# Sandwich block on eight cores: attention rounds skewed, residual in one VectorE operation, weight conversions in other stages

## The edit

- Residual: x1 is now x + rstd * (attention output), in one VectorE operation that reads PSUM. The mean's part is a constant of a row, which the next layer norm takes out again; it is kept in `nma` and subtracted in the last inverse. ScalarE no longer writes the normalized tile.
- Skew: the first norm's transposes of batch 1 and the second norm run one round later, and VectorE takes the statistics of the next row tile right behind the norm of this one.
- The residual has four buffers instead of two, the normalized tile two instead of three, and its transposed form one instead of two. The store of the bf16 rows also moves a round later.
- The first attention product of a batch waits for each scaled tile of V instead of for all.
- The 48 weight conversions are issued in other stages:

| stage | before | after |
|---|---|---|
| values, batch 0 | 8 | 0 |
| product M of the weights | 0 | 3 |
| projection G, batch 0 | 0 | 6 |
| scores, batch 0 | 8 | 11 |
| rounds, batch 0 | 16 | 6 |
| values, batch 1 | 0 | 5 |
| projection G, batch 1 | 0 | 6 |
| scores, batch 1 | 8 | 11 |
| rounds, batch 1 | 8 | 0 |

```diff
-        xr = [RG[:, i * 1024:(i + 1) * 1024] for i in range(2)]
-        tb = [RG[:, 2048 + i * 1024:2048 + (i + 1) * 1024] for i in range(3)]
-        xfT = [RG[:, 5120 + i * 1024:5120 + (i + 1) * 1024] for i in range(2)]
+        xr = [RG[:, i * 1024:(i + 1) * 1024] for i in range(4)]
+        tb = [RG[:, 4096 + i * 1024:4096 + (i + 1) * 1024] for i in range(2)]
+        xfT = RG[:, 6144:7168]
...
+            q.wait_ge(v_r, TT)
+            for gti in (TT, TT + 1):
+                q.dma_start(out=xs(gti), in_=rows(x_in, gti)).then_inc(d_x1[gti % 2], 16)
+
+            def load_residual(i):
+                q.dma_start(out=xr[i % 4], in_=rows(x_in, i)).then_inc(d_xr[i % 4], 16)
+
+            def store_xn2(i):
+                q.wait_ge(g_xb, i + 1)
+                q.dma_start(out=rows(xn2d, i), in_=xn2b[i % 2]).then_inc(d_xns[i % 2], 16)
+
             for b in range(NB):
                 q.wait_ge(t_sc, (b + 1) * TT)
-                for kb in range(2):
-                    q.dma_start(out=xr[kb], in_=rows(x_in, b * TT + kb)).then_inc(d_xr[kb], 16)
-                if b == 0:
-                    q.wait_ge(v_r, TT)
-                    for gti in (TT, TT + 1):
-                        q.dma_start(out=xs(gti), in_=rows(x_in, gti)).then_inc(d_x1[gti % 2], 16)
+                for kb in range(4):
+                    load_residual(b * TT + kb)
                 for kb in range(TT):
                     i = b * TT + kb
                     q.wait_ge(v_x1, i + 1)
-                    q.dma_start(out=rows(x1d, i), in_=xr[kb % 2]).then_inc(d_x1s[kb % 2], 16)
+                    q.dma_start(out=rows(x1d, i), in_=xr[i % 4]).then_inc(d_x1s[i % 4], 16)
                     if b == 0 and kb + 2 < TT:
                         q.wait_ge(v_r, TT + kb + 1)
                         q.dma_start(out=xs(TT + kb + 2), in_=rows(x_in, TT + kb + 2)).then_inc(d_x1[kb % 2], 16)
-                    q.wait_ge(g_xb, i + 1)
-                    q.dma_start(out=rows(xn2d, i), in_=xn2b[kb % 2]).then_inc(d_xns[kb % 2], 16)
-                    if kb + 2 < TT:
-                        q.wait_ge(s_xn2, i + 1)
-                        q.wait_ge(d_x1s[kb % 2], 16 * (i // 2 + 1))
-                        q.dma_start(out=xr[kb % 2], in_=rows(x_in, i + 2)).then_inc(d_xr[kb % 2], 16)
+                    if kb >= 1:
+                        store_xn2(i - 1)
+                        if kb + 3 < TT:
+                            q.wait_ge(s_xn2, i)
+                            q.wait_ge(d_x1s[(i - 1) % 4], 16 * ((i - 1) // 4 + 1))
+                            load_residual(i + 3)
...
-            k = 0
-            for j in range(8):
-                g.wait_ge(t_V, 2 * j + 1)
-                convert(k)
-                k += 1
+            turns = iter(range(3 * NEXP))
+
+            def convert_next(ready, value):
+
+                g.wait_ge(ready, value)
+                convert(next(turns))
+
+            for j in (1, 6, 11):
+                convert_next(t_M, j)
             for b in range(NB):
-                for j in range(8):
-                    g.wait_ge(t_sc, b * TT + 2 * j + 1)
-                    convert(k)
-                    k += 1
+                if b == 1:
+                    for j in (1, 4, 7, 10, 13):
+                        convert_next(t_V, TT + j)
+                for j in (1, 6, 11, 16, 21, 26):
+                    convert_next(t_G, b * NCH * DS + j)
+                for j in (1, 2, 4, 5, 7, 8, 10, 11, 13, 14, 15):
+                    convert_next(t_sc, b * TT + j)
...
-                    g.tensor_copy(xn2b[kb % 2], tb[kb % 3]).then_inc(g_xb, 1)
-                    if k < 3 * NEXP:
-                        convert(k)
-                        k += 1
+                    g.tensor_copy(xn2b[kb % 2], tb[kb % 2]).then_inc(g_xb, 1)
+                    if b == 0 and kb in (1, 4, 7, 10, 13, 15):
+                        convert(next(turns))
+            assert next(turns, None) is None
...
             def attend(b, kb):
                 i = b * TT + kb
                 if kb == 0:
-                    t.wait_ge(v_vs, (b + 1) * TT)
-                    t.wait_ge(s_exp, (b + 1) * TT)
+                    t.wait_ge(s_exp, (b + 1) * TT - 1)
                 if kb >= 2:
-                    t.wait_ge(s_t, i - 1)
+                    t.wait_ge(v_x1, i - 1)
                 for qc in range(TT):
+                    if kb == 0:
+                        t.wait_ge(v_vs, b * TT + qc + 1)
...
-                    if b == 0:
-                        rows_T(TT + kb)
+                    if b == 0 and kb >= 1:
+                        rows_T(TT + kb - 1)
                     if kb >= 2:
                         gate_T(i - 2)
                     if kb >= 3:
                         gate_mm(i - 3)
+                if b == 0:
+                    rows_T(NT - 1)
...
-            def normalize(b, kb):
-                i = b * TT + kb
-                sd(2 + kb % 2, (v_sta, i + 1), s_sda)
+            def normalize(i):
+                sd(4 + i % 2, (v_stb, i + 1), s_sdb)
+                s.wait_ge(v_mb, i + 1)
+                if i >= 2:
+                    s.wait_ge(t_gt, i - 1)
+                    s.wait_ge(g_xb, i - 1)
+                s.activation(tb[i % 2], xr[i % 4], AF.Identity, bias=mrstd(4 + i % 2),
+                             scale=rstd(4 + i % 2)).then_inc(s_xn2, 1)
+
+            def attended(b):
                 if b == 0:
-                    sd(kb % 2, (v_st1, TT + kb + 1), s_sd1)
-                s.wait_ge(v_ma, i + 1)
-                if i >= 3:
-                    s.wait_ge(t_gt, i - 2)
-                    s.wait_ge(g_xb, i - 2)
-                s.activation(tb[kb % 3], bank(2 * (kb % 2), 2), AF.Identity, bias=mrstd(2 + kb % 2),
-                             scale=rstd(2 + kb % 2)).then_inc(s_t, 1)
+                    sd(0, (v_st1, TT + 1), s_sd1)
+                for kb in range(TT):
+                    i = b * TT + kb
+                    if kb >= 1:
+                        normalize(i - 1)
+                    sd(2 + kb % 2, (v_sta, i + 1), s_sda)
+                    if b == 0 and kb >= 1:
+                        take_xnT(TT + kb - 1)
+                    if kb >= 2:
+                        take_xfT(i - 2)
+                    if kb >= 3:
+                        take_logits(i - 3)
+                    if b == 0 and kb + 1 < TT:
+                        sd((kb + 1) % 2, (v_st1, TT + kb + 2), s_sd1)
+                normalize(b * TT + TT - 1)
                 if b == 0:
-                    take_xnT(TT + kb)
-                if kb >= 2:
-                    take_xfT(i - 2)
-                sd(4 + kb % 2, (v_stb, i + 1), s_sdb)
-                s.wait_ge(v_mb, i + 1)
-                s.activation(tb[kb % 3], xr[kb % 2], AF.Identity, bias=mrstd(4 + kb % 2),
-                             scale=rstd(4 + kb % 2)).then_inc(s_xn2, 1)
-                if kb >= 3:
-                    take_logits(i - 3)
+                    take_xnT(NT - 1)
...
-            def residual(b, kb):
-                i = b * TT + kb
-                v.wait_ge(t_av, i + 1)
-                stats(2 + kb % 2, bank(2 * (kb % 2), 2), v_sta)
+            def attended(i):
+
+                bk = 2 * (i % 2)
+                own.after(v.reciprocal(rstd(2 + i % 2), rstd(2 + i % 2)))
+                v.tensor_scalar(out=col(nma, i), in0=mean(2 + i % 2), scalar1=rstd(2 + i % 2), scalar2=None, op0=ALU.mult)
+                v.wait_ge(d_xr[i % 4], 16 * (i // 4 + 1))
+                v.scalar_tensor_tensor(out=xr[i % 4], in0=bank(bk, 2), scalar=rstd(2 + i % 2), in1=xr[i % 4],
+                                       op0=ALU.mult, op1=ALU.add).then_inc(v_x1, 1)
+                v.wait_ge(v_x1, i + 1)
+                stats(4 + i % 2, xr[i % 4], v_stb)
+
+            def residuals(b):
                 if b == 0:
-                    stats1(TT + kb)
-                inverse(2 + kb % 2, (s_sda, i + 1)).then_inc(v_ma, 1)
-                if b == 0:
-                    norm1(TT + kb)
-                    key_share(TT + kb)
-                v.wait_ge(s_t, i + 1)
-                v.wait_ge(d_xr[kb % 2], 16 * (i // 2 + 1))
-                v.tensor_tensor(out=xr[kb % 2], in0=tb[kb % 3], in1=xr[kb % 2], op=ALU.add).then_inc(v_x1, 1)
-                v.wait_ge(v_x1, i + 1)
-                stats(4 + kb % 2, xr[kb % 2], v_stb)
-                inverse(4 + kb % 2, (s_sdb, i + 1)).then_inc(v_mb, 1)
+                    stats1(TT)
+                for kb in range(TT):
+                    i = b * TT + kb
+                    if kb >= 1:
+                        inverse(4 + (i - 1) % 2, (s_sdb, i)).then_inc(v_mb, 1)
+                    v.wait_ge(t_av, i + 1)
+                    stats(2 + kb % 2, bank(2 * (kb % 2), 2), v_sta)
+                    if b == 0:
+                        norm1(TT + kb)
+                        if kb + 1 < TT:
+                            stats1(TT + kb + 1)
+                    v.wait_ge(s_sda, i + 1)
+                    attended(i)
```

(49 more changed lines are left out.)

## The program it belongs to

```python
def attn(x):                       # x: (16, 2048, 1024) f32
    q, k, v = x @ Wq.T + bq, x @ Wk.T + bk, x @ Wv.T + bv
    w = softmax(q @ k.T / 32, axis=-1)
    return einsum('bqk,bqd->bkd', w, v)        # the weights are used transposed

def ffn(x):                        # 16 experts (1024 -> 512 -> 1024), 4 chosen per token
    weights, indices = gate(x)                 # logits, softmax, two of four groups, top 4
    y = sum over the chosen experts of weight * (silu(x @ w1) * (x @ w3)) @ w2
    z = (silu(x @ ws1) * (x @ ws3)) @ ws2      # shared expert
    return y + z

x = x + layernorm(attn(layernorm(x)))          # the residual of the attention rounds
x = x + layernorm(ffn(layernorm(x)))
```

## Baseline

| | us |
|---|---|
| median of 3 runs | 2730.33 (2726.94 to 2803.43) |
| the profiled execution, span of its slowest core | 2734.9 |
| busy in it: PE / DVE / ACT / POOL | 2209.2 / 1022.8 / 807.2 / 691.1 |

### Its profile

The page is one execution under the profiler, slowest core; times in us unless marked ns, Lnnn a source line. Parts: engine busy times, 40 slices in busy tenths (PEclk is TensorE's granted clock), DMA queues, the critical chain, the costliest instruction groups (busy, mean ns, idle before and its releaser), DMA issues.

```text
span 2734.9 us, 41115 instructions; the slowest of 8 cores (2686.9 to 2734.9 us)
## 1 busy us (share of the span) xinstructions
PE 2209.2 (81%) x14908; PEld 1439.6 (53%) x14908; DVE 1022.8 (37%) x1899; ACT 807.2 (30%) x1116; POOL 691.1 (25%) x665
## 2 busy tenths in 40 slices
PE   4699977668999859884999999999999996445884
PEld 2244434445444435651767676777677775224562
DVE  3440444554234324467122222222222224545565
ACT  2123323331222313310333333333333331222332
POOL 1000001110001100001334343444344432544544
PEclk9899987999999879885999999999999998777997
DMA  9831779995057996101566565556655665777766
GB/s 179 127 41 16 78 123 170 168 169 79 1 56 91 184 159 151 54 32 35 164 195 201 193 183 173 177 185 205 197 178 186 179 138 201 240 250 232 261 233 214
DMA packets 170981, 417.05 MB, mean 152 GB/s; under 512 B 39936, under 2 KB 72720, under 8 KB 164640
## 3 DMA queue, kind: packets, MB, share of 16 engines
q0 software_dynamic: 113264, 221.91, 41.0%
q1 hardware_dynamic: 57520, 192.51, 20.1%
HBM read 546.38 MB, written 179.31 MB: 265 GB/s over the span
## 4 chain that ended last, share of the span: by engine, by line
PE 63%; DMA 15%; DVE 11%; issue 6%; POOL 3%; ACT 1%; DVEq 0%; SPq 0%; POOLq 0%; ACTq 0%
PE PS L773 20%; PE PS L795 12%; PE PS L639 8%; DMA RA<-wb,XNB 7%; PE PS L653 6%; PE PS L605 5%; PE PS L622 4%; DMA x1d<-RG 4%; PE PS L746 2%; PE PS L672 2%; DVE RG L1305 2%; POOL RV L540 2%; DVE lnb L1033 1%; PE PS L663 1%; DVE lnb L1034 1%
## 5 line engine op out<-in xcount | busy, mean ns | idle before, releaser
L773 PE MATMUL PS<-XS,RA 128*128 128x256 bf16 x5056 | 583.4, 274 | 26.7 <-DMA RA<-wb,XNB 24.8
L773 PEld LDWEIGHTS PS<-XS,RA 128*128 128x128 bf16 x5056 | 489.9, 98 | 87.7 <-issue 30.6
L495 POOL DMA_INDIRECT RA<-wb,XNB x237 | 235.1, 992 | 524.9 <-PE PS L773 247.6
L965 ACT COPY XS<-PS 128x1024 bf16<-128x1024 bf16 x190 | 192.1, 1011 | 537.5 <-PE PS L746 495.9
L795 PE MATMUL PS<-RA 128*128 128x512 bf16 x1264 | 285.6, 379 | 17.6 <-DMA RA<-wb,XNB 16.9
L1278 DVE COPY RA<-PS 128x512 f32<-128x512 f32 x158 | 109.3, 692 | 490.5 <-PE PS L795 476.4
L1270 DVE TENSOR_TENSOR RA<-RA,PS 128x512 bf16<-128x512 f32 x222 | 151.2, 687 | 336.1 <-PE PS L773 301.6
L795 PE MATMUL PS<-RM,RA 128*128 128x512 bf16 x512 | 134.9, 426 | 162.6 <-DVE RG L1297 113.6
L653 PE MATMUL PS<-RV,RA 128*128 128x512 bf16 x1024 | 249.1, 406 | 12.9 <-DVE RV L1084 12.9
L773 PE MATMUL PS<-XS,RX 128*128 128x256 bf16 x2048 | 234.6, 276 | 0.8 <-issue 0.8
L639 PE MATMUL PS<-RX,RG 128*128 128x512 bf16 x1024 | 221.3, 379 | 2.1 <-ACT RG L884 2.1
(11 more groups left out here) (180 smaller groups left out, 2287.3 us busy)
## 6 DMA issues: line engine op xcount, KB each, us to landing
yd<-RA SPq DMA_DIRECT2D x158, 512.0 KB
wb<-w POOLq DMA_DIRECT2D x48, 1024.0 KB, 16.8
RG<-x SPq DMA_DIRECT2D x32, 512.0 KB, 11.4
x1d<-RG SPq DMA_DIRECT2D x32, 512.0 KB, 6.5
RG<-x1d SPq DMA_DIRECT2D x32, 512.0 KB, 5.4
out<-RG SPq DMA_DIRECT2D x32, 512.0 KB, 4.6
RA<-x SPq DMA_DIRECT2D x16, 512.0 KB, 10.2
XS<-x SPq DMA_DIRECT2D x16, 512.0 KB, 7.7
```

Of the source, the lines that this page charges most:

```text
L495: g.indirect_dma_start(out=dst, out_offset=None, in_=src, in_offset=bass.IndirectOffsetOnAxis(ap=col(widx, i), axis=0), bounds_check=last_ ...
L773: ins = t.matmul(bank((0 if first else 2) + j)[:, (gp % 2) * 256:(gp % 2 + 1) * 256], W[:, c0:c0 + P], XT[n % 2][:, a * 256:(a + 1) * 256] ...
L965: s.copy(blocks(XT[n % 2], DS)[:, :, q * P:(q + 1) * P], blocks(bankb(7), DS)).then_inc(s_xT, 1)
```

## On the chip

New time over old: 0.944, so faster.

| | before | after |
|---|---|---|
| median of the runs, us | 2737.47 (2726.94 to 2803.43, 4 runs) | 2577.97 (2566.27 to 2592.05, 4 runs) |
| ratio | | 0.944, interval 0.939 to 0.950 |
| profiled execution, slowest core, us | 2734.9 | 2564.7 |
| rounds of batch 0 (median of eight cores), us | 278.5 | 185.4 |
| rounds of batch 1 (median of eight cores), us | 216.4 | 147.2 |

The change took 5.6% off. The forecast was 2630 us with 2585 as its lower bound: the direction was right and the gain too small. The last two lines of the table are worked out from the profiled execution of every core: the time from a batch's last score matmul to the first values matmul of batch 1, or to the last attention product. They hold 93 + 69 = 162 us; the other stages moved by less than 5 us on the two slowest cores.

A forecast was written before the change was run, and what follows sets the result against it. It took batch 0 to be bound by a loop of tile load and VectorE, batch 1 by TensorE's rounds with shared weights landing: 2730 - 50 (batch 0) - 55 (batch 1) + 5 (final inverse) = 2630 us, range 2585 to 2685.

The forecast's parts named there:

- a round of 13.5 us: Batch 0's attention rounds: a load of 6 to 6.5 us plus 7 us of VectorE behind it, down from 17.0 us.
- a stage of 165 us: Batch 1's attention rounds: sixteen clean rounds are 152 us, 165 with shared weights still landing, saving 55 us.
- a chain of engines (product, VectorE's norm, transposes): Batch 0's 17.0 us rounds before: after the 6.93 us product TensorE stands still until VectorE's norm lets the transposes start.
- a loop of the next row tile's load and VectorE's work: Batch 0 after: a tile loads only after VectorE's last operation of a round and is wanted early in the next.
- 5 us were set aside for conversions that drain out of the scores: Batch 0's rounds: about 5 us of the saving lost while conversions issued in the score stage drain.
- The early values stage: Value stage ahead of the attention rounds: a chain of engines that gains nothing.
- The longer last inverse: Final inverse at the kernel's end: grows longer and costs some 5 us.
- The 11.5 us of matmul: Batch 0's rounds: matmul that could run back to back once transposes move a round later; a floor not expected.
- The rival: Batch 0: conversions spill from scores, loads 18 us, rounds 25 us, 2800 us in all; chance 0.04 of slower by over 2%.

## Afterwards

### Why the gain was larger than forecast

The main cause of the measured 5.6%: in the attention rounds of batch 0 the new order of work took TensorE off a chain of engines, and the conversions that left the stage shortened the load that then became the limit; together this made 278.5 us into 185.4. In batch 1 fewer transfers and four buffers, in the new order, made 216.4 us into 147.2, which is nearly TensorE's own work (144.3 us). The forecast had the limits right in both stages and mis-sized what was left: a round of 13.5 us in batch 0, where 12.0 were measured, and a stage of 165 us in batch 1, where 147.2 were measured.

- **Batch 0, what bound it.** The forecast said a chain of engines (product, VectorE's norm, transposes), and no transfers. Shown: the kernel before with the conversions alone moved kept rounds of 17.0 us and a stage of 278 us, while the DMA share over the stage fell on the same core from 0.77 to 0.47.
- **Batch 0, what would bind it afterwards.** The forecast said a loop of the next row tile's load and VectorE's work, since the load is issued after the round's last VectorE operation. Shown: the chain after is made of these two, and with that last operation moved ahead and the load issued earlier the round fell from 12.0 to 10.4 us and the stage from 185.4 to 169.4 us.
- **Batch 0, the size of the loop: the term that was off.** The forecast took a load of 6 to 6.5 us and 7 us of VectorE, and a round of 13.5 us. Measured over fourteen rounds: 5.8 us of load and 6.25 us of VectorE and waits between engines, 12.0 us in all. That is 1.5 x 16 = 24 us. Another 9 us come from the stage's length before, which the forecast took as 16 x 17.0 = 272 us and which was 281 us on the slowest core; 5 us were set aside for conversions that drain out of the scores, and no round shows them; 1 us is the forecast's own product, 16 x 3.5, which is 56 and not 55. Together 39 us, nearly all of the difference between the forecast saving of 50 us and the 90 us measured on the slowest cores.
- **Batch 0, order and conversions together.** The conversions alone gave nothing, everything else without them 48 us (230.5 us), both 93 us. With the conversions left in the stage the same loop had loads of 9 to 10 us. The Trainium skill, "DMA: Bandwidth & Descriptors" (section "Issuing engines are not separate DMA queues"), says that transfers started by different engines run on the same 16 DMA engines and interleave. The traces agree: the row tile's load, issued by SyncE, had a median of 4.8 us between 380 and 540 us when GpSimd issued six conversions in the stage, and 9.7 us in the same stretch when it issued sixteen.
- **Batch 0, the skew's share.** With the transposes alone put back behind their own product the stage took 228.6 us, so the skew is worth 43 of the 93 us. The rounds of one core of each kernel (stages of 190.6 and 227.7 us) show where: 12 us in the first three rounds, 14 us because each of the twelve later rounds then takes at least 13.4 us, and 14 us because TensorE's clock fell to its lower level in six of them (up to 16.5 us); about 2 us go back at the stage's end. On two other cores the clock was low in most rounds, and the stage took 261 and 263 us. The kernel before paid this too: its transposes of the row tile took 1.01 us after 5.4 us of standing still, against 0.61 us where none was ahead of them. The Trainium skill, "TensorE: Matmul & The Clock Gate" (section "What's actually happening"), says that the throttled clock is the default and that activity releases it; the granted clock, 0.50 in the matmuls behind such a wait and 1.00 again within the next product, agrees.
- **Batch 0, the rest of the 93 us.** Without the skew a round still fell from 17.0 to 13.4 us where the clock stayed at its higher level. The wait ahead of the transposes went from 5.4 to 3.3 us, since the statistics of the row tile no longer stand ahead of its norm, and the matmuls behind it from 4.7 to 3.2 us, with the clock; these make the 3.6 us. That is a reading of the traces: no run takes the earlier statistics or the residual's single operation out alone.
- **Batch 1: the second term that was off.** The forecast took 165 us, above the 152 us of sixteen rounds, because the shared weights still land. They do (DMA share 1.04 for the first 83 us), and single reloads still took up to 31 us, but with four buffers only one of them made VectorE wait (10.6 us). The 152 us were too many as well, since the first three rounds lack some or all of the transposes and gate logits. On the slowest cores the stage went from 226.6 to 146.8 us, so 80 us were saved and not 55: 18 us by the length after, 7 us by the length before, which the forecast took as 220 us. With two buffers the stage took 160.5 us, with the conversions put back 172.4 us, with the conversions alone moved 165.4 us: the conversions alone give 50 us, the rest of the change alone 44 us of the 69, and neither reaches TensorE's own work alone. Which part of that rest gives the 44 us was not separated; next to the moved conversions the four buffers give 13.
- **The rest.** The early values stage did not move, as forecast (scores of batch 0 ended at 362 us before, 364 after, on the slowest cores). The longer last inverse was to cost 5 us; all that follows batch 1 took 4 us less. The 11.5 us of matmul that the forecast saw as a floor are what a round's matmuls took before, part of them at the lower clock; with no wait ahead they took 9.94 us. The rival, tile loads of 18 us and rounds of 25 us, did not appear: the loads on the chain took 3.9 to 9.5 us.

### What to carry to other kernels

A skew that removes one wait sets a new loop; write down for each buffer which operation releases it and how long before its next use, since here moving one operation of 1.2 us ahead of the statistics, with the load behind it, took another 16 us off the stage. Before moving transfers out of a stage, ask whether a transfer ends the waits there: in one stage of this kernel that move alone gave nothing, in the other 50 us. When TensorE stands still in every round, count the lower clock of the matmuls behind the wait as well as the wait.

### What the runs showed of the hardware

- Full DMA engines cost almost nothing in one stage: in the first 83 us of batch 1's rounds after the change the DMA share was 1.04 at 226 GB/s, and TensorE was busy for 80.3 us of them.
- With the skew undone, equal waits ahead of the transposes were followed by either clock level: on core 0 a wait of 3.34 us left the transposes at the higher level (0.61 us; a round of 13.4 us), and in the next round a wait of 3.34 us was followed by the lower one (1.01 us; a round of 16.2 us).
